# Audio tower on one core: prologue issued inside the attention block, a hand-written last attention step, weight preparation spread over later stages, feed-forward loops written out

**Trace summary.** The page is one execution under the profiler, slowest core; times in us unless marked ns, Lnnn a source line. Parts: engine busy times, 40 slices in busy tenths (PEclk is TensorE's granted clock), DMA queues, the critical chain, the costliest instruction groups (busy, mean ns, idle before and its releaser), DMA issues. The chain is left out here.

```text
span 845.2 us, 15311 instructions
## 1 busy us (share of the span) xinstructions
PE 617.8 (73%) x5162; PEld 463.7 (55%) x5162; DVE 610.1 (72%) x949; ACT 432.7 (51%) x622; POOL 187.6 (22%) x239
## 2 busy tenths in 40 slices
PE   2535699899999999999999865399997720002998
PEld 1224577778777777787777643144443300002998
DVE  5736777778887788887788756256679995995442
ACT  0510444666545665545665343144498862444772
POOL 1320222112221122221122000000035552650000
PEclk9976999999999999999999865599999975555999
DMA  6333023232133331233321200000043302661343
GB/s 169 100 124 44 15 32 58 45 58 42 29 56 44 56 56 31 38 56 44 56 48 27 41 1 12 13 0 0 0 170 158 149 37 73 219 220 49 115 131 98
DMA packets 40063, 57.37 MB, mean 68 GB/s; under 512 B 5820, under 2 KB 31868, under 8 KB 40028
## 3 DMA queue, kind: packets, MB, share of 16 engines
q1 hardware_dynamic: 38876, 56.13, 26.7%
q10 hardware_dynamic: 1152, 0.79, 0.5%
HBM read 25.06 MB, written 19.13 MB: 52 GB/s over the span
## 5 line engine op out<-in xcount | busy, mean ns | idle before, releaser
L758 DVE TENSOR_REDUCE mx<-ps 126x2 f32<-126x504 f32 (+1 forms) x192 | 125.1, 675 | 45.0 <-PE ps L619 44.5
L1406 PE MATMUL ps<-wdT,oh 128*126 128x256 f16 x384 | 65.7, 279 | 93.6 <-DVE ol L1366 93.6
L834 ACT ACTIVATE pt<-sbr 126x504 f32<-126x504 f32 x192 | 115.1, 617 | 30.5 <-DVE sbr L749 29.3
L749 DVE TENSOR_TENSOR sbr<-ps,biasT 126x504 f32<-126x504 f32 x192 | 120.6, 674 | 9.9 <-PE ps L637 9.3
L1406 PEld LDWEIGHTS ps<-wdT,oh 128*126 128x126 f16 x384 | 48.6, 140 | 94.5 <-DVE ol L1366 94.5
L616 PE MATMUL ps<-biasN,identb 126*126 126x504 bf16 x192 | 75.2, 392 | 21.1 <-DMA k_st<-kl 21.1
L910 POOL TENSOR_TENSOR h<-h,bc 126x512 f32<-126x512 f32 x16 | 20.3, 1268 | 273.5 <-ACT h L850 273.5
L619 PE MATMUL ps<-k_st,q_st 65*126 65x252 f16 (+1 forms) x512 | 75.3, 249 | 0.0
L1077 PE MATMUL ps<-x2t,wgT 128*128 (+1 forms) x288 | 63.9, 387 | 11.0 <-DVE x2t L1120 11.0
L1077 PE MATMUL ps<-x2t,wuT 128*128 (+1 forms) x288 | 63.4, 376 | 11.2 <-ACT raw L1246 11.1
L637 PE MATMUL ps<-q_st,k_st 66*126 66x252 f16 (+1 forms) x512 | 67.5, 252 | 3.3 <-DMA q_st<-mneg 3.3
(11 more groups left out here) (181 smaller groups left out, 1430.5 us busy)
## 6 DMA issues: line engine op xcount, KB each, us to landing
up_raw<-raw SPq DMA_DIRECT2D x14, 756.0 KB, 3.2
raw<-up_raw SPq DMA_DIRECT2D x14, 756.0 KB, 4.3
q_st<-qh SPq DMA_DIRECT2D x32, 128.0 KB, 3.9
k_st<-kh SPq DMA_DIRECT2D x32, 128.0 KB, 4.0
res<-hall SPq DMA_DIRECT2D x16, 252.0 KB
hin<-res SPq DMA_DIRECT2D x16, 252.0 KB
out<-y SPq DMA_DIRECT2D x16, 252.0 KB
xin<-in_x SPq DMA_DIRECT2D x16, 128.0 KB, 3.7
```

Of the source, the lines that this page charges most:

```text
L749: nc.vector.tensor_tensor(sbr[0:TT, n % 4].rearrange("p (h w) -> p h w", w=w), ps[0:TT, score_bank[name, n], 0:2 * N].rearrange("p (h w) - ...
L758: nc.vector.tensor_reduce(mx[0:TT, 0 if w == TT else 1, heads[0]:heads[-1] + 1], ps[0:TT, score_bank[name, n], 0:2 * N].rearrange("p (h w) ...
L834: nc.scalar.activation(pt[0:TT, n // 3 % 2, n % 3], sbr[0:TT, n % 4], ACT.Exp).then_inc(S["exp_r"], 1)
L1406: last = nc.tensor.matmul(ps[0:TT, s, t * C:(t + 1) * C], o[par][:, m, rows], wdT[:, w, m], start=(m == 0 and i == 0), stop=(m == MT - 1 a ...
```

**Timings so far.**

| what | us |
|---|---|
| median of 3 runs | 842.63 |
| fastest and slowest run | 839.97, 850.68 |
| profiled execution | 847.05 |
| its span, first to last instruction | 845.2 |

**Task.**

```python
h = tok(x)                    # x (16, 256, 128): windows of 5 rows @ W, + b, relu, then gamma, beta, mean, var: (16, 252, 256)
h = h + attn(layernorm(h))    # 16 heads of 16, causal, relative position bias per head, @ Wo + bo
h = h + ffn(layernorm(h))     # inner width 768

def ffn(x):                   # act_qdq: one step for a whole tensor, from its largest magnitude / 32767, then rounding
    x = act_qdq(x)
    up = act_qdq(x @ lpbq_dequant(w_up).T)
    gate = act_qdq(x @ lpbq_dequant(w_gate).T)
    sig = fixed_qdq_u16(sigmoid(gate))
    gate = act_qdq(gate * sig)
    o = act_qdq(gate * up)
    return o @ lpbq_dequant(w_down).T      # lpbq_dequant: 4-bit rounding in blocks of 32, a step per block
```

**Modification.**

1. **First block merged.** What the first block did is now issued at the head of the attention block (`sp_first`, `pool_first`, `dve_first`, `act_first`, `pe_first`), with its tiles laid over tiles that are used later. The convolution weights, the first input element and their scale come first; q and k weights after that; v and o weights hang on steps -2 and -1 (`whi`, `wlo`). Largest magnitudes go over the partitions by a PE transpose of a broadcast column and a DVE maximum (`spread`, `power`) and no longer by GpSimd. The identity and the anti-diagonal matrix are inputs (`diagonals`). Bias rows for `P1` are no longer turned round: `P1`'s bias product takes `antib` instead of `identb`, and reads the window straight from DRAM. The eight turned products of the other bias hang on step -1 (`flip`, `flipT`).
2. **rstd.** The reciprocal root of the variance stays a column: GpSimd computes it, PE spreads it into a row (`rstd_ps`), DVE multiplies it in. The convolution's bias product comes last in its group.
3. **Orders.** The maximum `ax` of element b-2 stands in `DVE_ORDER` before the first `P1` piece. Step 15 has orders of its own (`PE_LAST`, `DVE_LAST`, `ACT_LAST`), and `OT1` has another PSUM bank from step 15 on.
4. **Weights.** Only the gate weight is prepared in steps 15 and 16. SP loads it at the head of step 15. The up and down weights are prepared in the gate stage (`up_and_down`, `late_high`, `late_low`).
5. **Feed-forward.** No loops. Reductions over partitions by PE and DVE. The first two up products stand before the last two gate products (`SEQ`), up has five buffers (`RING`), 5 of 16 units are never spilled. ACT makes up's integers too. The sigmoid's table is asked for at the start. Down works the first element pair in six pieces (`pieces_of`). It stands in the same block.

```diff
+        def spread(pe, first, end, bank, at):
+            pe.wait_ge(S["wamax"], end)
+            for i in range(first, end):
+                last = nc.tensor.transpose(ps[:, bank, at + (i - first) * 128:at + (i - first + 1) * 128],
+                                           wam[:, i:i + 1].broadcast_to([128, 128]), identf[:])
+            last.then_inc(S["wspread"], 1)
...
+        def pe_first(pe):
...
+            pe_step(pe, -3, 1)
+            spread(pe, 0, 1, 4, 256)
+            pe.wait_ge(S["vec_ready"], 2)
+            pe.wait_ge(S["lines_sb"], 4)
+            for k in range(KT):
+                last = nc.tensor.transpose(ps[:, 0, k * 128:(k + 1) * 128], var[:, k:k + 1].broadcast_to([128, 128]),
+                                           identf[:])
+            last.then_inc(S["rstd_ps"], 1)
+            spread(pe, 1, 5, 5, 0)
...
-        DVE_ORDER = [P2[0], P2[1], ("kl", 1), P2[2], P2[3], P2[4], P2[5], ("on", -1, 0), P1[0], ("on", -1, 1),
+        DVE_ORDER = [P2[0], P2[1], ("kl", 1), P2[2], P2[3], P2[4], P2[5], ("on", -1, 0), ("ax", -2), P1[0], ("on", -1, 1),
...
+        PE_LAST = P2[0:4] + [("PV", -1, 3)] + P2[4:6] + [("OT0", -1, 0), ("PV", 0, 0), P2[6], ("OT1", -1, 0), P2[7],
+                  P2[8], ("onT", -1, 0), ("PV", 0, 1), P2[9], P2[10], P2[11], ("wo", -1, 0), ("wo", -1, 1),
+                  ("PV", 0, 2), ("x2T", -1, 0)]
+        DVE_LAST = P2[0:6] + [("on", -1, 0), P2[6], ("on", -1, 1), P2[7], P2[8], ("ax", -2), ("onl", -1)] + P2[9:12] + [
+                    ("h2", -1), ("stats2", -1)]
...
-            nc.gpsimd.partition_all_reduce(col[dst], col[src], 128, ABSMAX).then_inc(S["par"], 1)
+            nc.tensor.transpose(spread_at(name), col[name].broadcast_to([128, 128]), identf[:]).then_inc(S["par"], 1)
...
+        def gathered(dve, name):
+            wait(dve, "par", SPREAD.index(name) + 1)
+            small(dve, nc.vector.tensor_reduce(col["p" + name], spread_at(name), X, ALU.max))
...
+        SEQ = [("g", t) for t in range(TL - 2)] + [("u", 0), ("g", TL - 2), ("u", 1), ("g", TL - 1)]
+        SEQ += [("u", t) for t in range(2, TL)]
...
+                integers(1)
+                for c in range(CH - 1):
+                    if c + 2 < CH:
+                        integers(c + 2)
+                    largest_gate(2 * c)
+                    up_and_down(c)
+                    if 0 <= 2 * c - 5 < len(late):
+                        late_low(2 * c - 5)
+                    largest_gate(2 * c + 1)
+                    if 0 <= 2 * c - 4 < len(late):
+                        late_low(2 * c - 4)
...
+                high(0)
+                nc.scalar.activation(sig[0][:, 0:1], wscale[:, 0:1], ACT.Sigmoid)
+                high(1)
+                for c in range(CH - 1):
+                    if c + 2 < CH:
+                        high(c + 2)
+                    for t in (2 * c, 2 * c + 1):
+                        keep(t)
+                        if 5 <= t < 5 + len(late):
+                            late_high(t - 5)
```

1199 lines of the change are left out of this document (640 added, 559 removed).

**After the run.** New time over old: 0.9455, so faster.

The changed kernel takes 801.05 us (median of 4 runs, 796.87 to 802.43), the kernel before 845.70 us in the runs beside it (839.97 to 850.68): ratio 0.9455, 95% interval 0.9423 to 0.9487. The profiled execution took 800.07 us with a span of 798.1. The forecast was 790, range 771 to 813. The kernel before that was measured here has a median 3.1 us above the 842.63 from which the forecast was made.

A forecast was written before the change was run, and what follows sets the result against it. Each stage was priced by its own bound: latency chains in prologue and last step, PE in steady steps, gate and down, DVE in both elementwise stages. Terms sum to -52.7: 847.05 to 794.3 profiled, median 790, range 771 to 813.

The forecast's parts named there:

- the rival with the short prologue: Prologue: first convolution product only at 28, gain 28 instead of 36.7 us, bias window 2 more, time 801; chance 0.14.
- Prologue, -36.7: Prologue, 104.6 to about 67.9 us: earlier convolution product -27.5, `xnl` wait -7.6, rstd +1.2, `P1` to `P2` -2.8.
- The term for the first product: Prologue: the first convolution product starts at about 19.6 instead of 47.06, 27.5 us earlier; it could be 17 or 28.
- Steady steps, 0: Steady steps, 386.5 us: no change, the added `ax` of 0.67 us covered by DVE's waits for PE; uncovered +7.7.
- Last step, -14.5: Last step, 50.0 to 35.5 us: `ax` -8, `OT1` bank -1, GpSimd's reduction replaced -5.6; bounds -11 to -17.
- The term for `ax`: Last step: without twelve `ax` of 0.67 us among DVE's `P2` additions in step 15, 8 us less.
- Gate stage, +19.2: Gate stage, 71.0 to 90.2 us: moved work gives 84.1, two waits before the seventh and ninth product 6.1; +12 to +26.
- First elementwise, -6.9: First elementwise stage, 88.6 to 81.7 us: three up maxima ahead -4.9, earlier p, one gathering +1.0; bounds -4 to -9.
- second, -13.1: Second elementwise stage, 70.1 to 57.0 us: DVE at 3.3 per unit, 52.8, plus 4.2; bounds -9 to -15.
- a sign of being wrong: Second elementwise stage: ACT releasing DVE was listed as showing the forecast wrong; ACT binding was priced at 2 us more.
- Down, -0.7: Down stage, 74.4 to 73.7 us: smaller first pieces, no meeting of the engines; bounds +1 to -3.
- The slow clock through the gate stage: Gate stage: TensorE stays at 1.2 of 2.4 GHz, products take 7.64 instead of 3.82 us, median 853; chance 0.02.

The follow-up runs named there:

- e11: Changed kernel with the reciprocal root of the variance sent to DRAM and back as a row on SP's queue, not spread by TensorE: 804.22 us.
- e4: Changed kernel with the first convolution product no longer behind the spreading of the other four weight maxima, q and k halves behind `relu`: 800.79 us.
- e10: Changed kernel with the edits of e9, e1 and e4 together: 797.59 us, ratio to the kernel before 0.9376.
- e3: Changed kernel with the `ax` maxima taken out of the steady steps and put back in step 15, mostly behind its score additions: 805.34 us.
- e8: Changed kernel with step 15 in the other steps' order, twelve `ax` between its score additions and none in the steady steps: 807.73 us.
- e6: Changed kernel with integers and high half of x made three pairs ahead instead of two in the gate stage: 801.73 us.
- e9: Changed kernel with all integers of x before the first gate maximum, ACT's high half behind a copy, late transposes behind products 9 to 14: 801.67 us.
- e2: Changed kernel with the up and down weights' rounding moved off DVE, GpSimd multiplying and ACT rounding: 800.16 us.
- e1: Changed kernel with all gate products ahead of all up products, one up unit before the first product p instead of three: 798.61 us, ratio 0.9363.
- e5: Changed kernel with the five maxima over the partitions taken on GpSimd again: 811.84 us.
- e12: Changed kernel with GpSimd making up's integers in the second elementwise stage, as before: 803.38 us.

**Why the prediction was right, and where it was not.**

**The total.** The forecast of the profiled execution was 794.3; it took 800.07. The 5.8 us are the terms below. The rest of the 11 us to the median is that I scaled by the profiled execution lying 4.4 us above the median, while the changed kernel's median lies 1.0 above its profile. That the median of 801.05 is the 801 of the rival with the short prologue is chance: the prologue's gain was the forecast one. The upper end of the range, 813, is not the sum of what it names: 801 and 7 more give 808.

**Prologue, -36.7 against -36.4.** The marks came at 17.2, 32.9, 46.0 and 67.9 (forecast 19.6, 34.2, 47, 68). The term for the first product was too small by 2.4, and what follows it too short by about as much. That these cancel is luck of this profile: in the other eight with this head the first product came at 18.0 to 19.3 and the first `P1` at 46.6 to 48.2, so up to that mark the prologue is 0.6 to 2.2 us longer in them. The wait for `xnl` fell from 7.61 to 1.60 and did not vanish. The side remark that the root's column gains nothing by itself holds within 1 us (e11). What the step took for granted, that an earlier product carries through to `P1`, holds only in part: e4 passes on half at most, e10 nothing.

**Steady steps, 0 against +3.4.** `ax` is hidden (e3), as forecast; that the stage grows by other causes was put at nothing. But each of the loop's steps is 0.11 us longer, with a wait of `P1` for its stacked tile of 1.08 instead of 0.97; the steps before and behind the loop are longer too, and 0.9 goes where `P1` of the second element waits 3.00 us for its tile and 0.31 before. This 0.9 is taken out of what the prologue had just gained between the first `P1` and the first `P2` (1.6). Why stays open: the loop's step was 25.8 in every experiment, and the kernel before has only the one profile.

**Last step, -14.5 against -13.5, with the wrong parts.** I gave 8 us to `ax`, since twelve times 0.67 stood on DVE and PV started late. The engine was busy, but not all of that was on the path: `ax` and the order together give 4 to 6 us (e8). By one profile each, which is less than the spread of this block, `ax` makes 3.9 of it in the old order (60.7 less 56.8) and 1.9 in the new one (e3). The term for `ax` is the one that failed. The reduction is worth 5.3: from the maximum over the elements (534.37 and 493.18) to the integers of x it took 6.7 us and now 1.4. Some 3 to 4 of the 13.4 are left, for `OT1`'s bank and the four `ax` in step 16 of before, which were not tried apart. That the sum came out is luck: the excess for `ax` stood in for these.

**Gate stage, +19.2 against +17.7.** Two waits came, as forecast, but before the fifth and seventh product instead of the seventh and ninth, with 4.5 us instead of 6.1, and one slow product for 1.7 (forecast: none, 2.7 if one came). Together that is 6.2, the forecast 6.1, so the 1.5 us lie in the other terms: a group of transposes between two products costs 0.43 us and not 0.63, and spreads, gathering and scalars 2.0 and not 2.5. Three arrangements (the changed kernel, e6, e9) lose 6.2, 7.2 and 7.4 us; taking 7.0 us off DVE gives back 0.5 (e2, without the first three products), since GpSimd holds up what is left. What the stage has is DVE work with deadlines on it, not one badly placed instruction.

**First elementwise, -6.9 against -7.5**, and **second, -13.1 against -11.3.** The first product p comes 5.5 us behind the stage's start, forecast 5.0, and a unit takes 4.92 as long as the maximum of up is among its passes, forecast 5.04. In the second stage the rate (3.28 us a unit) was right. The stage's forecast was short by 1.8: ACT's two passes limit the first two units (idle 1.13 at 670.61), so that the sixteen take 53.8 and not 52.8, and the start and the scalars take 5.0 and not 4.2. ACT as the releaser of DVE was named as a sign of being wrong; it came, for two units.

**Down, -0.7 against +0.5.** The small pieces start TensorE 1.8 us after the stage's start, where it was 4.1. They leave gaps of 0.29 to 0.36 us between them, and TensorE stays at its lower level (0.50) until some 9.6 us behind the first product, where it was 6. The window that holds the rise in the changed kernel (0.50 before it, 1.00 behind), and the window just before the rise in the kernel before, which comes at its very end (1.00 from 781 on):

```profile
733.00:735.00 2.00, 2.00 (x13) 2.00 (x13) 0.95 (x1) 2.00 (x2) 0.00 (x0) 0.61 0.00 0
```

```profile
779.00:781.00 2.00, 2.00 (x11) 2.00 (x10) 0.05 (x1) 1.97 (x3) 0.00 (x0) 0.51 0.00 0
```

**The rivals.** The slow clock through the gate stage did not come: waits of 1.17 us left the clock, one of 3.37 cost a single product. The range held the time; no rival's case occurred as a whole.

**What was missed as a rival.** The moved up products. I priced both sides (7.6 + 0.8 on TensorE, 4.9 back on DVE) and did not set them against each other. e1 shows the balance: the order costs 5 us by the stages, and the changed kernel is faster without it.

**What else was missed.** GpSimd's reductions were priced only where DVE waits for them. e5 shows a further price at the head of a program that contains them, some 2 us at the first `P1`.

**What to carry to other kernels.**

Work that is moved out of a stage bound by one engine into one bound by another has two prices, and they belong side by side: here two up products cost 7.9 us in the gate stage and save 2.9 in the next. Before an instruction is given as the cause of a late start, ask what the start waits for once it is away: twelve maxima, 8 us of DVE's time, were worth 2 to 4. And where an in-order engine both frees another's buffers and waits for a third, making more ahead does not help as long as the waiting instruction stands in front of the freeing one.

**What the runs showed of the hardware.**

- GpSimd paid 5.9 to 8.5 us at each of three changes between a partition reduction and other operations (e5), and nothing between two reductions, even after 87 us without work. It shows as "issue". Where GpSimd had been idle for 6 to 7 us when the reduction's input came (the kernel before, 701.03 and 769.42), no wait was left.
- With these reductions in the program, GpSimd's first operation on data started at 18.04 us (e5), without them at 5.9 to 6.8.
- A DVE pass of 0.74 us took 1.89 and 2.58 us while a tensor-tensor pass of GpSimd ran, and both times ended 0.54 us behind it (e2). A DVE maximum over 1512 elements beside such a pass kept its 1.67 us, and an ACT copy its 1.41.
- After a wait of 3.16 to 4.33 us TensorE's next product in the gate stage was 1.5 to 1.7 us longer (changed kernel, e2, e6, e9); after waits of 1.2 and 1.6 us it was not. The first three products of the stage took 13.0 us in e12 and 14.2 in the changed kernel, with a granted clock of 0.89 and 0.82.
- The part up to `xi` differs between runs of the same code by several us. From the last element's first `P1` to `xi` it took 56.3 us in the changed kernel and 51.2 in e6, which has the same instructions there; the granted clock of the first 20 us of it was 0.76 and 0.91. The kernel before had 0.77 in that place. The first product moved between 17.2 and 19.3 us with the landing of the first DMAs (always 3.4 us behind the start of the maxima that wait for them). From the first to the last element's first `P1`, e1 and e11 took 395.3 and 395.5, the others 391.6 to 393.3.
